# A recurrence in split float16: high and low part of the state as 64 columns, other VectorE work behind the low parts

## The diff under test

The low state is stored beside the high state, and both are scaled by 128. One matmul with the high weights then takes both parts as 64 columns, with its result in 64 columns too. The low weights still take the high part alone, so a step is 16 matmuls of 32 columns and 16 of 64. VectorE adds the two groups of 32 columns of each half into SBUF. ScalarE takes one full tanh of each half from there, and after both halves it writes their high parts as scaled copies. VectorE takes the low parts from these. VectorE's other work moves behind the low parts of each step, except the decay of the spike gate, which stands between the additions and the low parts; two of its pieces (the low part of the normalised input, and the squares) go to GpSimd. The bias enters the gates as a matmul of two rows instead of a copy by ScalarE, and the gates are computed for four consecutive steps at a time instead of for the odd or even steps. The scale computations of the setup follow from it.

```diff
             def pe_xgate(pe, g, p, part, half):
+                for m in range(2):
+                    out = ps_h[half][part][:, m, :, 0, :]
+                    nc.tensor.matmul(out, b_parts[:, cols], b_ones[:], start=(m == 0), stop=False, ...)
                     for k in range(KI):
                         for w, x in ((i_hi, inp_hi), (i_lo, inp_hi), (i_hi, inp_lo)):
+                            last = nc.tensor.matmul(out, w[:, k, cols], x[p][:, k, steps], start=False, ...)
...
             def pe_block(pe, g, p, ahead1=True, ahead2=True, behind=True):
+                    def low(k, half):
+                        for m in range(2):
+                            nc.tensor.matmul(ps_h[half][s // 4][:, m, s % 4, 0, :],
+                                             w_lo[:, k, ...], h_parts[:, q, 0, k, r, :], ...)
+                    def high(k, half):
+                        for m in range(2):
+                            ins = nc.tensor.matmul(ps_h[half][s // 4][:, m, s % 4, :, :],
+                                                   w_hi[:, k, ...], h_parts[:, q, :, k, r, :], ...)
+                        if k == KH - 1:
                             ins.then_inc(psum_ready[half], 1)
                     pe.wait_ge(hi_ready[0], g * T + s + 1)
-                    for half in range(2):
-                        mm(half, first_ks, w_hi, h_hi)
-                        mm(half, first_ks, w_lo, h_hi)
-                    pe.wait_ge(hi_ready[1], g * T + s + 1)
-                    mm(0, last_ks, w_hi, h_hi)
-                    mm(0, last_ks, w_lo, h_hi)
-                    pe.wait_ge(lo_ready[0], g * T + s + 1)
-                    mm(0, first_ks, w_hi_s, h_lo)
-                    pe.wait_ge(lo_ready[1], g * T + s + 1)
-                    mm(0, last_ks, w_hi_s, h_lo, last=True)
-                    mm(1, last_ks, w_hi, h_hi)
-                    mm(1, last_ks, w_lo, h_hi)
-                    mm(1, first_ks, w_hi_s, h_lo)
-                    mm(1, last_ks, w_hi_s, h_lo, last=True)
+                    for k in (0, 1):
+                        low(k, 0)
+                        low(k, 1)
+                    pe.wait_ge(lo_ready[0], g * T + s + 1)
+                    for k in (0, 1):
+                        high(k, 0)
+                        high(k, 1)
+                    pe.wait_ge(hi_ready[1], g * T + s + 1)
+                    for k in (2, 3):
+                        low(k, 0)
+                        low(k, 1)
+                    pe.wait_ge(lo_ready[1], g * T + s + 1)
+                    for half in range(2):
+                        high(2, half)
+                        high(3, half)
...
             def act_block(act, g, p, ahead1=True, ahead2=True, ahead3=True, behind=True):
                 for s in range(T):
                     for half in range(2):
-                        act.wait_ge(psum_ready[half], g * T + s + 1)
-                        z = ps_h[half][s % 2][:, p, :, s // 2, :]
-                        nc.scalar.activation(h_hi[p][:, 2 * half:2 * half + 2, s, :], z, ACT.Tanh,
-                                             scale=z_undo[:, 0:1]).then_inc(hi_ready[half], 1)
-                        nc.scalar.activation(h[half][:], z, ACT.Tanh, scale=z_undo[:, 0:1]
+                        act.wait_ge(zs_ready[half], g * T + s + 1)
+                        nc.scalar.activation(h[half][:], z_sum[half][:], ACT.Tanh, scale=z_undo[:, 0:1]
                                              ).then_inc(h_ready[half], 1)
+                    for half in range(2):
+                        act.wait_ge(h_ready[half], g * T + s + 1)
+                        nc.scalar.mul(h_hi[p][:, 2 * half:2 * half + 2, s, :], h[half][:], H_SCALE
+                                      ).then_inc(hi_ready[half], 1)
...
             def dve_block(dve, g, p, ...):
                 for s in range(T):
                     for half in range(2):
-                        dve.wait_ge(h_ready[half], g * T + s + 1)
-                        dve.wait_ge(hi_ready[half], g * T + s + 2)
-                        nc.vector.tensor_tensor_reduce(h_lo[p][...], h[half][:], h_hi[p][...], H_SCALE, ...
-                                                       ).then_inc(lo_ready[half], 1)
+                        dve.wait_ge(psum_ready[half], g * T + s + 1)
+                        nc.vector.tensor_reduce(z_sum[half][:], ps_h[half][s // 4][:, :, s % 4, :, :]
+                                                .rearrange("q m a b -> q m b a"), AX_X, ALU.add
+                                                ).then_inc(zs_ready[half], 1)
                     if behind3:
                         dve_decay(dve, g - 3, 1 - p, s)
+                    for half in range(2):
+                        dve.wait_ge(hi_ready[half], g * T + s + 2)
+                        nc.vector.scalar_tensor_tensor(h_lo[p][...], h[half][:], H_SCALE, h_hi[p][...],
+                                                       ALU.mult, ALU.subtract).then_inc(lo_ready[half], 1)
+                    if s in (1, 2) and ahead1:
+                        dve_ilo(dve, g + 1, 1 - p, s - 1)
+                    if s == 3 and behind:
+                        dve_y(dve, g - 1)
+                    if s == 4 and behind2:
+                        dve_guard(dve, g - 2)
                     if s in (6, 7) and ahead2:
+                        dve_inp(dve, g + 2, s - 6)
...
```

More of the change, by code:

```diff
@@ L43 @@
 BN_MAX = 182.0
-H_SCALE = 2.0 ** 12
+H_SCALE = 2.0 ** 7
+B_SCALE = 2.0 ** 13
 NEG = -1.0e30
@@ L105, in rnn_layer @@
         b_g = st.sb("b_g", [128, KH])
+        b_row = st.sb("b_row", [1, 2, RH])
+        b_split = st.sb("b_split", [1, 2, RH], F16)
+        b_parts = st.sb("b_parts", [2, RH], F16)
+        b_ones = st.sb("b_ones", [2, Q], F16)
         stat_w = st.sb("stat_w", [C, 2, 32])
@@ L109, in rnn_layer @@
         mean_w = st.sb("mean_w", [C, C])
-        w_abs = st.sb("w_abs", [128, 4, 6])
-        w_scale = st.sb("w_scale", [128, 2, 6])
+        w_abs = st.sb("w_abs", [128, 4, 7])
+        w_scale = st.sb("w_scale", [128, 2, 7])
         s_z = st.sb("s_z", [128, 1])
@@ L122, in rnn_layer @@
         xn_lo = st.sb("xn_lo", [C, T, B], F16)
-        s_fit = st.sb("s_fit", [128, 2])
+        s_fit = st.sb("s_fit", [128, 3])
         s_all = st.sb("s_all", [128, 1])
+        s_w = st.sb("s_w", [128, 1])
+        s_b = st.sb("s_b", [128, 1])
+        y_undo = st.sb("y_undo", [128, 1])
         s_in = st.sb("s_in", [128, 1])
         z_undo = st.sb("z_undo", [128, 1])
-        b_seed = st.sb("b_seed", [128, KH])
-        b_tile = st.sb("b_tile", [128, KH, T // 2, B])
-        none = st.sb("none", [128, 2])
+        z_sum = [st.sb(f"z_sum{half}", [128, 2, B]) for half in range(2)]
+        h = [st.sb(f"h_full{half}", [128, 2, B]) for half in range(2)]
         b_out = st.sb("b_out", [C, 1])
@@ L179, in rnn_layer @@
         memp = st.sb("memp", [B, T])
-        ps_h = [[st.ps(f"ps_h{s}{i}", [128, 2, 2, T // 2, B]) for i in range(2)] for s in "ab"]
-        h = [st.ps(f"ps_t{s}", [128, 2, B]) for s in "ab"]
+        ps_h = [[st.ps(f"ps_h{s}{i}", [128, 2, T // 2, 2, B]) for i in range(2)] for s in "ab"]
+        ps_g = st.ps("ps_g", [128, 2, 2, B])
         ps_z = st.ps("ps_z", [128, KI, T * B])
         ps_y = st.ps("ps_y", [128, 512])
-        ps_w = [ps_h[0][i][:].rearrange("q g m t b -> q (g m t b)") for i in range(2)]
+        ps_w = [ps_h[0][i][:].rearrange("q m t a b -> q (m t a b)") for i in range(2)]
         loaded = st.sem("rnn_loaded")
@@ L217, in rnn_layer @@
         bits_set = st.sem("bits_set")
-        seed_ready = st.sem("seed_ready")
+        zs_ready = [st.sem(f"zs_ready_{s}") for s in "ab"]
+        row_step = st.sem("row_step")
+        bias_split = st.sem("bias_split")
+        bias_ready = st.sem("bias_ready")
         lo_ready = [st.sem(f"lo_ready_{s}") for s in "ab"]
@@ L247, in rnn_layer @@
         mem_ready = st.sem("mem_ready")
[L249 to L252, removed]
+        NLOADS = 16
+        CONSTS = 7
+        SPLITS = 4
         def tokens(g):
@@ L299, in pe_inproj, with pe_xgate @@
                 last.then_inc(z_ready, 1)
-            def pe_xgate(pe, g, p, n):
-                half, odd = GATES[n]
-                if n == 0:
+            def pe_xgate(pe, g, p, part, half):
+                if part == 0 and half == 0:
                     pe.wait_ge(ilo_ready, g + 1)
-                pe.wait_ge(seed_ready, 4 * g + n + 1)
-                for m in (2 * half, 2 * half + 1):
+                steps = slice(part * (T // 2) * B, (part + 1) * (T // 2) * B)
+                for m in range(2):
+                    cols = slice((2 * half + m) * 128, (2 * half + m + 1) * 128)
+                    out = ps_h[half][part][:, m, :, 0, :]
+                    nc.tensor.matmul(out, b_parts[:, cols], b_ones[:], start=(m == 0), stop=False, skip_group_check=True)
                     for k in range(KI):
                         for w, x in ((i_hi, inp_hi), (i_lo, inp_hi), (i_hi, inp_lo)):
```

(116 more changed lines are left out.)

37 lines of the change are left out of this document (12 added, 25 removed).

## The computation

```python
seq = jnp.transpose(xn, (0, 2, 3, 1)).reshape(B, H * W, C)          # 32 x 1024 x 128
inp = tanhshrink(jnp.einsum('blc,ic->bli', seq, w_in) + b_in)        # 256 values
xgate = jnp.einsum('bli,hi->blh', inp, w_ih) + b_ih + b_hh           # 512 values
def step(h, xg):
    h_new = jnp.tanh(xg + h @ w_hh.T)
    return (h_new, h_new)
_, hs = jax.lax.scan(step, h0, xgate_t)                              # 1024 steps
out_seq = jnp.einsum('blh,oh->blo', outputs, w_out) + b_out
...
x = x + _L0_conv_ref(...);  t = t + attention(ln(t));  t = t + experts(ln(t))
```

## Where the time went without the edit

| | |
|---|---|
| median of 3 runs | 2966.62 us (2961.81 to 2968.17) |
| profiled execution, its time | 2955.57 us |
| profiled execution, its span | 2953.6 us |
| granted TensorE clock, mean | 0.972 |
| busy: TensorE | 2752.6 us (93%) |
| busy: weight loads of TensorE | 2501.9 us (85%) |
| busy: VectorE | 1758.3 us (60%) |
| busy: ScalarE | 2032.7 us (69%) |
| busy: GpSimd | 803.9 us (27%) |

### Its profile

One profiled execution on the slowest core, in us unless ns is written; L12 is line 12 of the kernel. 1 busy time (PEld: TensorE's weight loads), 2 busy tenths in 40 slices (PEclk: granted clock), 3 DMA queues, 4 the chain that ended last, 5 costly groups with the idle time before them and its releaser, 6 DMA issues. The chain is left out here.

```text
span 2953.6 us, 152487 instructions
## 1 busy us (share of the span) xinstructions
PE 2752.6 (93%) x64289; PEld 2501.9 (85%) x64289; DVE 1758.3 (60%) x9990; ACT 2032.7 (69%) x6705; POOL 803.9 (27%) x1371
## 2 busy tenths in 40 slices
PE   1899999999999999999999999997999999898675
PEld 0799999999999999999999999995888888788332
DVE  7455555555555555555555555557777778788015
ACT  5677777777777777777777777774877888454000
POOL 3222222222222222222222222222221121232241
PEclk9999999999999999999999999998999999999677
DMA  7000000000000000000000000001100110111687
GB/s 273 4 5 5 5 5 5 5 5 5 5 5 5 5 5 5 5 5 5 5 5 4 5 5 5 5 5 47 37 30 37 37 37 16 43 40 51 226 267 307
DMA packets 63693, 115.84 MB, mean 39 GB/s; under 512 B 24768, under 2 KB 29696, under 8 KB 62880
## 3 DMA queue, kind: packets, MB, share of 16 engines
q1 hardware_dynamic: 52864, 90.18, 8.8%
q0 software_dynamic: 6624, 9.71, 0.9%
q10 hardware_dynamic: 3520, 6.20, 0.6%
HBM read 79.31 MB, written 25.30 MB: 35 GB/s over the span
## 5 line engine op out<-in xcount | busy, mean ns | idle before, releaser
L507 DVE CUSTOM_DVE_ANT_1 h_parts<-ps_ta,h_parts 128x64 f16<-128x64 f32 x1024 | 230.1, 225 | 658.7 <-ACT ps_ta L427 657.2
L425 ACT ACTIVATE h_parts<-ps_ha,z_undo 128x64 f16<-128x64 f32 x1024 | 318.5, 311 | 318.0 <-PE ps_ha L347 281.3
L347 PE MATMUL ps_ha<-h_parts,w_hi 128*128 128x32 f16 x8192 | 519.7, 177 | 0.2
L347 PE MATMUL ps_ha<-h_parts,w_lo 128*128 128x32 f16 x8192 | 514.9, 176 | 0.0
L347 PE MATMUL ps_hb<-h_parts,w_lo 128*128 128x32 f16 x8192 | 514.8, 176 | 0.0
L347 PE MATMUL ps_hb<-h_parts,w_hi 128*128 128x32 f16 x8192 | 514.6, 176 | 0.0
L347 PEld LDWEIGHTS ps_ha<-h_parts,w_hi 128*128 128x128 f16 x8192 | 395.2, 96 | 62.7 <-issue 52.3
L347 PE MATMUL ps_ha<-h_parts,w_hi_s 128*128 128x32 f16 x8192 | 368.3, 176 | 0.0
L347 PE MATMUL ps_hb<-h_parts,w_hi_s 128*128 128x32 f16 x8192 | 359.7, 176 | 0.0
L347 PEld LDWEIGHTS ps_hb<-h_parts,w_hi 128*128 128x128 f16 x8192 | 350.0, 96 | 0.0
L347 PEld LDWEIGHTS ps_ha<-h_parts,w_lo 128*128 128x128 f16 x8192 | 350.0, 96 | 0.0
(11 more groups left out here) (285 smaller groups left out, 7898.4 us busy)
## 6 DMA issues: line engine op xcount, KB each, us to landing
w<-in_w SPq DMA_DIRECT2D x32, 1024.0 KB, 8.2
r_b<-s_ln SPq DMA_DIRECT2D x32, 512.0 KB, 3.6
out_y<-x_sb SPq DMA_DIRECT2D x32, 512.0 KB, 14.5
x_sb<-in_x SPq DMA_DIRECT2D x7, 2048.0 KB, 23.6
s_wn<-wn POOLq DMA_DIRECT2D x16, 512.0 KB, 3.0
sm<-rows SPq DMA_DIRECT2D x384, 1.0 KB, 2.1
wn_c<-s_wn ACTq DMA_DIRECT2D x11, 512.0 KB, 8.9
wn_c<-s_wn SPq DMA_DIRECT2D x5, 512.0 KB, 8.4
```

Of the source, the lines that this page charges most:

```text
L347: ins = nc.tensor.matmul(ps_h[half][i][:, p, m % 2, s // 2, :], w[:, k, m * 128:(m + 1) * 128], hx[q][:, k, r, :], start=False, stop=last, ...
L425: nc.scalar.activation(h_hi[p][:, 2 * half:2 * half + 2, s, :], z, ACT.Tanh, scale=z_undo[:, 0:1]).then_inc(hi_ready[half], 1)
L507: nc.vector.tensor_tensor_reduce(h_lo[p][:, 2 * half:2 * half + 2, s, :], h[half][:], h_hi[p][:, 2 * half:2 * half + 2, s, :], H_SCALE, -3 ...
```

## Expected

The prediction took the step-to-step loop through TensorE, VectorE and ScalarE, about 1.98 us, as the bound and put a step at 2.0 us. 1024 x 0.13 us = 133 us on 2967 gave 3100 us, range 3000 to 3210.

## Measured

The kernel now needs 10.4% more time.

| | before | after |
|---|---|---|
| median | 2964.22 us (4 runs, 2955.35 to 2968.17) | 3269.82 us (4 runs, 3263.05 to 3272.15) |
| span of the profiled execution | 2953.6 us | 3270.3 us |
| first to last step of the recurrence | 92 to 2005 us | 93 to 2309 us |

The change makes the kernel slower: the ratio is 1.104, with an interval of 1.1017 to 1.1063. The medians differ by 306 us. Between the two profiled executions, whose spans differ by 317 us, the recurrence grew by 303 us; nearly all of the rest lies behind it.

The account below looks back on a forecast made before the run.

Parts of the forecast that it names:

- TensorE set the pace of the kernel before: Recurrence before the change: TensorE busy for all 200 of 200 us at full clock, one step taking 1.87 us.
- TensorE's work no longer counts after the change: Recurrence after the change: TensorE's own work about 1.5 us a step, other blocks' work fitting its gap of about 0.9 us.
- the loop through VectorE and ScalarE: Step-to-step loop after the change: about 1.98 us, setting a step of 2.0 us.
- From the start of the addition to TensorE's start: First part of the loop: addition about 0.30 us, tanh issued about 0.21 apart, high part about 0.27, hops about 0.03.
- From TensorE's start to the next addition: Second part of the loop: 28 matmuls in 0.72 us, plus about 0.2 us of start and pipeline end.
- VectorE's work for other blocks delays some additions: VectorE in the recurrence: pieces of 0.46 and 0.65 us delay some additions; loop about 1.98 us, step put at 2.0.
- The way to a faster kernel: Addition under 0.25 us, ScalarE issuing every 0.15: loop 1.78 us, time about 2875 us; chance of faster by over 0.2%: 0.15.

## Review

### Why the prediction was right in direction and too small in size

The forecast was 3100 us, between 3000 and 3210; measured were 3269.82 us. The main cause of the loss is the hop through VectorE: the addition of the two groups of columns stands between TensorE's sums and ScalarE's tanh in every step. With ScalarE reading PSUM directly (the low state's part left out of the sum), and all of VectorE's and TensorE's instructions still there, the changed kernel took 2997.12 us instead of 3269.82. With such a hop as the only edit, the kernel before took 3238.25 us instead of 2962.38. So the hop alone accounts for 273 us one way and 276 us the other, of a loss of 306 us. Part of the hop's price is that tanh then reads its input from SBUF, where its starts lie 0.25 us apart instead of 0.21.

- That TensorE set the pace of the kernel before was right. It was busy for 200 of 200 us, with a mean step of 1.87 us. With 40 of the 48 gate matmuls of each block of eight steps left out, that kernel gained 131 us, and no more because the steps that got shorter stopped at 1.52 us, the length of the old loop from one step's sums to the next.
- That TensorE's work no longer counts after the change, so that taking a third of the step's matmuls away gains nothing, was right. At full clock, the changed kernel with 40 gate matmuls per block left out still needed 17.31 us for eight steps, the same as with them.
- That the loop through VectorE and ScalarE would set the new step was right, and its length was the step of the prediction that failed: the forecast put the loop at 1.98 us, and it is 2.13. Two terms were too small. From the start of the addition to TensorE's start it gave 1.03 us, measured 1.11: two tanh that read the added columns in SBUF start 0.25 us apart and the high part follows 0.24 us later, where the forecast carried over 0.21 us from tanh that read PSUM. From TensorE's start to the next addition it gave 0.95 us, measured 1.02: the sum had no wait for VectorE's low part, but the first eight matmuls, with the low weights, took only 0.20 us, and the next, which needs the low part, started 0.26 us after the first. These 0.15 us, times 1024, are 154 us of the 170 us by which the forecast of 3100 us fell short.
- That VectorE's work for other blocks delays some additions was right. The forecast gave it 0.02 us a step; measured, 2.16 less 2.13 is 0.03. Most of it is one turn of eight, 2.32 us long, where a VectorE instruction of otherwise 0.14 us lasts 0.62 us beside a subtraction that the change gave to GpSimd, which the forecast had no term for. Moving four of VectorE's pieces into its gap between the additions and the low parts gained 25 us.
- The way to a faster kernel, an addition under 0.25 us and ScalarE starting every 0.15 us, did not come: 0.29 and 0.25 us. By the forecast's own terms it would have given a loop of 1.81 us (1.98 less 0.05 and twice 0.06), not 1.78.

The other changed links brought little on the net. Putting back ScalarE's order, high part first, gave 22 us: turns without gates fell to between 2.01 and 2.04 us, but others grew to as much as 2.51. The fewer, wider matmuls brought no gain: even without the wait for the addition the changed kernel was 1.2% slower than the one before. Its loop was then 1.74 us, but four steps of eight took 2.06 us behind their gates. There TensorE spent 1.10 us (1005.03 to 1006.13) on twelve gate matmuls and two bias matmuls, where twelve at 0.055 us would take 0.66, an estimate. What the change would give without the bias matmuls was not tried.

### What to carry to other kernels

Where a step depends on the one before, compare two numbers: the work of the fullest engine in a step, and the length of the loop from one step's result to the next. Taking work off the fullest engine pays only down to the loop's length; a new link in that loop costs its latency in every step as soon as the slack is gone, and the engine that does it can no longer do other work at any time it likes. Price a link by rows that read the same memory. The room left under the mean step (here 0.35 us, against a hop of 0.39 to 0.44) tells that the loop takes over, but not the size of the loss: 0.44 less 0.35 is 0.09 us a step, or 92 us, and the hop alone cost the kernel before 276. The larger part came from other work that then stood in the loop's way, most of it VectorE's.

### What the runs showed of the hardware

- ScalarE's tanh of 128 x 64 values took 0.34 us from SBUF and 0.31 us from PSUM, with starts 0.25 and 0.21 us apart, in two kernels that differ in that operand. The Trainium skill, in Perfetto Trace Analysis, section Optimizing Scalar/DVE Operations, gives ScalarE an access overhead of about 93 ns on SBUF and about 51 ns on PSUM; an estimate from these figures is that the starts differ by about 0.04 us, and the trace agrees (0.25 less 0.21).
- A bias matmul with two rows cost TensorE about 0.31 us, from the start of the matmul ahead to the start of the one behind, where two steps between matmuls of 128 rows take 0.11. The timeline of the kernel after the change:

```profile
1000.41 0.22 PE L319 MATMUL ps_ha<-inp_lo,i_hi 128*128 128x128 f16 x1
...
1000.56 0.22 PE L316 MATMUL ps_ha<-b_ones,b_parts 2*128 2x128 f16 x1
...
1000.72 0.23 PE L319 MATMUL ps_ha<-inp_hi,i_hi 128*128 128x128 f16 x1
...
1000.78 0.22 PE L319 MATMUL ps_ha<-inp_hi,i_lo 128*128 128x128 f16 x1
```

Matmuls of 128 rows start 0.05 to 0.06 us apart, but 0.15 us pass before the one of two rows and 0.16 us behind it. The Trainium skill, in TensorEngine Tiling (Array Packing), section Key Properties, says that a change of tiling mode drains TensorE. A gap like this is what a drain would look like, but no run here shows that a matmul of two rows is such a change, or separates it from other causes.

- With 40 gate matmuls per block left out, the changed kernel's granted clock from 1000 to 1200 us was 0.88, a mix of the two levels of 2.4 and 1.2 GHz (1.00 from 1008 to 1028 us, 0.50 from 1037 to 1040), where it was 1.00 with all the work; TensorE was busy for 169 of these 200 us, against 181. At 1.00 eight steps took 17.31 us in both kernels, so the lower clock is what made that kernel 103 us slower than the one with more work.
